# An LSTM and graph kernel's last half: one fp32 mix product, earlier x products, ScalarE normalization of the half before, and new instruction orders

## What was changed

The last half's back becomes a fifth stream (l) of the planned orders. Its two x products stand ahead of the second-last half's mix products on TensorE, and its tokens stand between those mix products and the second-last half's z products. Its mix is one fp32 product per graph, of `normed` with an fp32 sum of the two parts of A_hat, and no longer waits for the fp16 split; the split is still made, for the copy of x that is kept, its low part now on VectorE behind the preparation of W2. The last `agg` pairs move to the buffer `h0T`. In the second-last half (the only wide one that has this back) the normalization moves from VectorE to ScalarE and the low part from VectorE to GpSimd. GpSimd's first split for z2 waits for the last half's low parts. All strings of ORDER are new; of these only the ends are shown, for PE, ACT, DVE and POOL in turn, and both calls of `keep_warm` and their waits are as before. The added functions `streams_of` and the semaphores' declarations are left out.

```diff
--- before.py
+++ after.py
@@ -150,13 +150,14 @@
         ops.append(("DVE", ("back", "residual", n), vector_us(BANK), [("back", "tokens", n, 1)]))
     for n in range(2):
         ops.append(("DVE", ("back", "stats", n), 2 * vector_us(2 * P), [("back", "residual", n)]))
-    ops.append(("DVE", ("back", "moments"), 0.08, [("back", "stats", 1)]))
-    ops.append(("POOL", ("back", "rstd"), 1.62, [("back", "moments")]))
+    ops.append(("DVE", ("back", "moments"), 0.16 if wide else 0.08, [("back", "stats", 1)]))
+    ops.append(("POOL", ("back", "rstd"), 1.95 if wide else 1.62, [("back", "moments")]))
     for n in range(2):
-        ops.append(("DVE", ("back", "normed", n), 1.02, [("back", "rstd")]))
+        ops.append(("ACT" if wide else "DVE", ("back", "normed", n), 1.4 if wide else 1.02, [("back", "rstd")]))
         ops.append(("ACT", ("back", "normed_high", n), scalar_us(BANK, 0) + 0.04, [("back", "normed", n)]))
     for n in range(2):
-        ops.append(("DVE", ("back", "normed_low", n), vector_us(BANK), [("back", "normed_high", n)]))
+        ops.append(("POOL" if wide else "DVE", ("back", "normed_low", n), 1.2 if wide else vector_us(BANK),
+                    [("back", "normed_high", n)]))
     for n in range(2):
         for i in range(4):
             after = [("back", "normed_low", n)] + ([("back", "mixed_low", 0)] if n and not wide else [])
@@ -170,6 +171,33 @@
         ops.append(("DVE", ("back", "z_stats", n), vector_us(BANK), [("back", "z_stored", n)]))
     return ops
 
+
+def last_stage():
+
+    ops = [("PE", ("last", "x", n), 0.86, [(LSTM_JOBS[-1], "act", "g") if n else ("mix1", "low", 1)]) for n in range(2)]
+    for n in range(2):
+        ops.append(("PE", ("last", "tokens", n), 0.50, [(LSTM_JOBS[-1], "low")]))
+        ops.append(("DVE", ("last", "stats", n), 0.67, [("last", "tokens", n)]))
+        ops.append(("DVE", ("last", "moments", n), 0.21, []))
+        ops.append(("POOL", ("last", "rstd", n), 1.1 + 0.2 * (n == 0), [("last", "moments", n)]))
+        ops.append(("DVE" if n else "ACT", ("last", "normed", n), 1.3, [("last", "rstd", n)]))
+    return ops
...
+def extra_needs(q, op):
+    if op == ("last", "moments", 0): return [(q - 1, ("back", "rstd"))]
+    if op == ("last", "rstd", 0): return [(q - 1, ("back", "normed", 1))]
+    if op in (("last", "normed", 0), ("last", "normed", 1)): return [(q - 1, ("back", "z", 3))]
+    return []
...
+        "ooooeeeeeoooooeoooobeeoooboooooeeooeeeebeeeeoooeeebeeeeeooeeoooooooobbbboooooooooooooooooooollbbbbbb"
+        "bbllbbbb",
...
+        "oeeooeeoooooooeeeeeooooeeebboooeebooeeeeooooeeboeoooboeeboooooeeebeeooooeeebeeoooooooooobbooobboobbb"
+        "bbbl",
...
+        "oeboooeebeooooooeeebeeoeoooeeebeeeooobobobobboooooooooooobbllllbbblb",
...
+        "bbbbbbbbll",
...
+        last_ahat = mixed[:, 0, 0:P]
...
@@ -518,6 +548,11 @@
             both = rows[:, n, :].bitcast(F16)
             return both[:, 0:BANK], both[:, BANK:2 * BANK]
 
+        def last_agg(n):
+
+            both = h0T[:, n, :].bitcast(F16)
+            return both[:, 0:BANK], both[:, BANK:2 * BANK]
+
         def front_to(g, h, n):
             return back_bank if paired(g, h) and n == 1 else front_bank
 
@@ -672,27 +707,44 @@
             pool.wait_ge(sem_degree, 4)
             nc.gpsimd.tensor_tensor(small[:, 3:4], small[:, 2:3], neg_half[:, 0:1], ALU.pow).then_inc(sem_setup_pool, 1)
 
+            def row_shift(u, at):
+
+                return nc.gpsimd.tensor_tensor(mean_rstd[u][:, at], minus_mean[u][:, at], rstd[u][:, at], ALU.mult)
+
             def emit(op, g, h):
-                wait(pool, ("back", "moments"), g, h)
-                signal(nc.gpsimd.tensor_tensor(rstd[0][:], veps[0][:], neg_half[:], ALU.pow), op, h)
+                if op[0] == "last":
+                    n = op[2]
+                    at = slice(4 * n, 4 * n + 4)
+                    if n == 0:
+                        wait(pool, ("back", "normed", 1), g, 0)
+                    pool.wait_ge(last_moments, 2 * n + 2)
+                    nc.gpsimd.tensor_tensor(rstd[0][:, at], veps[0][:, at], neg_half[:, at], ALU.pow).then_inc(last_rstd, 1)
+                    if n == 0:
+                        pool.wait_ge(last_rstd, 1)
+                        row_shift(0, at).then_inc(last_shift, 1)
+                    return
+                if op == ("back", "rstd"):
+                    wait(pool, ("back", "moments"), g, h)
+                    ins = nc.gpsimd.tensor_tensor(rstd[0][:], veps[0][:], neg_half[:], ALU.pow)
+                    if wide(g, h):
+                        ins.then_inc(wide_rstd, 1)
+                        pool.wait_ge(wide_rstd, 1)
+                        ins = row_shift(0, slice(0, GB))
+                else:
+                    n = op[2]
+                    wait(pool, ("back", "normed_high", n), g, h)
+                    ins = nc.gpsimd.tensor_tensor(part(n, 1), normed[:, n, :], part(n, 0), ALU.subtract)
+                signal(ins, op, h)
 
             run(pool, "POOL", emit)
-
-            def row_shift(u, at):
-
-                return nc.gpsimd.tensor_tensor(mean_rstd[u][:, at], minus_mean[u][:, at], rstd[u][:, at], ALU.mult)
-
-            for n in range(2):
-                at = slice(4 * n, 4 * n + 4)
-                pool.wait_ge(last_moments, 2 * n + 2)
-                nc.gpsimd.tensor_tensor(rstd[0][:, at], veps[0][:, at], neg_half[:, at], ALU.pow).then_inc(last_rstd, 1)
-                if n == 0:
-                    pool.wait_ge(last_rstd, 1)
-                    row_shift(0, at).then_inc(last_shift, 1)
+            wait(pool, (LSTM_JOBS[-1], "low"), GROUPS - 1, 1)
+            nc.gpsimd.tensor_tensor(last_ahat, ahatT_hi, ahatT_lo, ALU.add).then_inc(sem_last_ahat, 1)
+
             pool.wait_ge(sem_bn1, 2)
             nc.gpsimd.tensor_tensor(small[:, 6:8], small[:, 4:6], neg_half[:, 0:2], ALU.pow).then_inc(sem_bn1_pow, 1)
 
 
+            pool.wait_ge(last_parts, 2)
             for c in range(CHUNKS // TURN):
                 split, relus = turn_order(c)
                 for k, m in enumerate(split):
@@ -750,12 +802,28 @@
                     lstm_product(op, g, h)
                 elif op[0] == "back":
                     back_product(op, g, h)
+                elif op[0] == "last":
+                    last_product(op, g, h)
                 else:
                     front_product(op, g, h)
                 if op == ("mix1", "product", 1, 3) and isinstance(g, int) and (g, h) == (0, 0):
                     pe.wait_ge(sem_setup, 2)
                     mm(setup_bank[:, 0:P], adj_sb[:], scratch[:, 1, P:2 * P], start=True, stop=True
                        ).then_inc(sem_setup_pe, 1)
+
+            def last_product(op, g, h):
+                _, what, n = op
+                if what == "x":
+                    wait(pe, (LSTM_JOBS[-1], "act", "g") if n else ("mix1", "low", 1), g, h)
+                    mm(last_row_bank[n][:], ident[:], x_front[:, n, :], start=True, stop=False, skip_group_check=True)
+                else:
+                    wait(pe, (LSTM_JOBS[-1], "low"), g, h)
+                    for b in range(4):
+                        to = last_row_bank[n][:, b * P:(b + 1) * P]
+                        mm(to, h_hi[1][:, :, 4 * n + b], ident16[:], start=False, stop=False, skip_group_check=True)
+                        ins = mm(to, h_lo[1][:, :, 4 * n + b], ident16[:], start=False, stop=(b == 3),
+                                 skip_group_check=True)
+                    ins.then_inc(last_tokens, 1)
 
             def front_product(op, g, h):
                 stage, _, n, i = op
@@ -899,29 +967,20 @@
             run(pe, "PE", emit)
 
 
-            wait(pe, ("mix1", "low", 1), GROUPS - 1, 1)
-            for n in range(2):
-                if n:
-                    wait(pe, (LSTM_JOBS[-1], "act", "g"), GROUPS - 1, 1)
-                mm(last_row_bank[n][:], ident[:], x_front[:, n, :], start=True, stop=False, skip_group_check=True)
-            wait(pe, (LSTM_JOBS[-1], "low"), GROUPS - 1, 1)
-            for n in range(2):
-                for b in range(4):
-                    to = last_row_bank[n][:, b * P:(b + 1) * P]
-                    mm(to, h_hi[1][:, :, 4 * n + b], ident16[:], start=False, stop=False, skip_group_check=True)
-                    ins = mm(to, h_lo[1][:, :, 4 * n + b], ident16[:], start=False, stop=(b == 3), skip_group_check=True)
-                ins.then_inc(last_tokens, 1)
             wait(pe, ("back", "z_stats", 3), GROUPS - 1, 0)
             keep_warm(warm_bank, STAY_WARM)
             for n in range(2):
-                pe.wait_ge(last_parts, n + 1)
+                pe.wait_ge(last_normed[n], 1)
+                if n == 0:
+                    pe.wait_ge(sem_last_ahat, 1)
                 for i in range(4):
-                    ins = mix_rows(last_mix_bank[n], n, i)
+                    at = slice(i * P, (i + 1) * P)
```

(157 more changed lines are left out.)

## The program it belongs to

```python
# L0: two graph layers, then four LSTMs over windows of p = 1..4 nodes
h = relu(einsum('ts,bsh->bth', adj, x @ Wg0 + bg0))
h = relu(einsum('ts,bsh->bth', adj, h @ Wg1 + bg1))
for p in range(1, 5):
    nw = T // p
    wins = h[:, :nw * p].reshape(B * nw, p, H)
    last = lstm_last(Wih[p-1], Whh[p-1], bih[p-1], bhh[p-1], wins)   # last hidden state
    h = h.at[:, arange(nw) * p + p - 1].set(last.reshape(B, nw, H))
x = layernorm(x + h)                       # per row of 128
# L1: normalized adjacency, two linear layers with a batch norm over all rows behind each
A_hat = (adj + I) * dinv[:, None] * dinv[None, :]
agg = einsum('nm,bmd->bnd', A_hat, x)
r = relu(batchnorm(agg @ W1.T + b1, g1, be1))          # 256 channels
out = batchnorm(r @ W2.T + b2, g2, be2)
x = layernorm(x + out)
```

## The kernel as it stood

| what | value |
|---|---|
| median of 3 runs | 787.16 us |
| profiled execution: its own time | 785.19 us |
| its span | 783.4 us |
| mean granted TensorE clock | 0.995 |
| TensorE (PE) busy | 751.3 us, 96% |
| VectorE (DVE) busy | 714.3 us, 91% |
| ScalarE (ACT) busy | 611.4 us, 78% |
| GpSimd (POOL) busy | 90.5 us, 12% |

### Profiler output for the unedited kernel

One profiled execution on the slowest core, in us unless ns is written; L12 is line 12 of the kernel. 1 busy time (PEld: TensorE's weight loads), 2 busy tenths in 40 slices (PEclk: granted clock), 3 DMA queues, 4 the chain that ended last, 5 costly groups with the idle time before them and its releaser, 6 DMA issues.

```text
span 783.4 us, 15460 instructions
## 1 busy us (share of the span) xinstructions
PE 751.3 (96%) x5092; PEld 522.3 (67%) x5092; DVE 714.3 (91%) x1663; ACT 611.4 (78%) x1221; POOL 90.5 (12%) x111
## 2 busy tenths in 40 slices
PE   8999999999999999999999999999999898999874
PEld 6677777777677767776777677767766475444542
DVE  5888989899999999999999999999999999788898
ACT  4778687878787887787887878787868686599597
POOL 0000100000000000000000000000000100168462
PEclk9999999999999999999999999999999999999998
DMA  6000010100101010101010101010000011044356
GB/s 206 27 28 28 0 48 36 45 37 28 55 29 55 27 54 27 54 27 54 27 54 27 54 27 54 27 55 24 31 28 28 1 36 47 28 160 163 108 190 240
DMA packets 17694, 44.46 MB, mean 57 GB/s; under 512 B 2032, under 2 KB 3184, under 8 KB 17520
## 3 DMA queue, kind: packets, MB, share of 16 engines
q1 hardware_dynamic: 17504, 43.81, 15.6%
q10 hardware_dynamic: 144, 0.07, 0.0%
HBM read 27.09 MB, written 16.78 MB: 56 GB/s over the span
## 4 chain that ended last, share of the span: by engine, by line
PE 83%; DVE 12%; DMA 2%; ACT 1%; POOL 1%; issue 0%; DVEq 0%; SPq 0%
PE gate_bank L872 15%; PE gate_bank L873 15%; PE gate_bank L887 6%; PE gate_bank L897 6%; PE gate_bank L949 5%; PE front_bank L776 3%; PE front_bank L793 3%; PE front_bank L787 3%; PE front_bank L781 3%; PE gate_bank L880 3%; PE gate_bank L856 3%; PE gate_bank L857 2%; PE gate_bank L858 2%; DVE gate_i L1473 2%; PE back_bank L836 2%; PE back_bank L838 2%
## 5 line engine op out<-in xcount | busy, mean ns | idle before, releaser
L872 PE MATMUL gate_bank<-h_hi,w_hi 128*128 128x256 f16 (+2 forms) x528 | 162.0, 307 | 3.0 <-ACT gate_o L1043 1.3
L873 PE MATMUL gate_bank<-h_hi,w_lo 128*128 128x256 f16 (+2 forms) x528 | 161.7, 306 | 0.0
L1043 ACT ACTIVATE gate_i<-gate_bank,lstm_bias 128x512 f32<-128x512 f32 (+2 forms) x176 | 100.1, 569 | 35.9 <-PE gate_bank L897 22.6
L1043 ACT ACTIVATE gate_o<-gate_bank,lstm_bias 128x512 f32<-128x512 f32 (+2 forms) x176 | 99.8, 568 | 22.3 <-PE gate_bank L897 17.5
L887 PE MATMUL gate_bank<-h_lo,w_hi 128*128 128x256 f16 (+2 forms) x384 | 115.8, 301 | 0.0
L872 PE MATMUL gate_bank<-s_hi,w_hi 128*128 128x256 f16 (+2 forms) x384 | 112.6, 302 | 2.4 <-DVE s_hi L1320 2.2
L873 PE MATMUL gate_bank<-s_hi,w_lo 128*128 128x256 f16 (+2 forms) x384 | 112.5, 301 | 0.0
L1049 ACT ACTIVATE gate_f<-cell 128x512 f32<-128x512 f32 (+2 forms) x176 | 89.6, 511 | 26.2 <-DVE cell L1303 13.5
L1306 DVE SCALAR_TENSOR_TENSOR gate_f<-gate_o,gate_f 128x512 f32<-128x512 f32 (+2 forms) x176 | 93.9, 537 | 13.6 <-ACT gate_f L1049 12.8
L1043 ACT ACTIVATE gate_g<-gate_bank,lstm_bias 128x512 f32<-128x512 f32 (+2 forms) x176 | 99.8, 567 | 3.6 <-PE gate_bank L858 2.4
L897 PE MATMUL gate_bank<-s_lo,w_hi 128*128 128x256 f16 (+2 forms) x384 | 101.9, 302 | 0.0
(11 more groups left out here) (276 smaller groups left out, 1771.7 us busy)
## 6 DMA issues: line engine op xcount, KB each, us to landing
x_kept<-normed_parts SPq DMA_DIRECT2D x16, 512.0 KB, 2.6
z<-x_kept SPq DMA_DIRECT2D x16, 512.0 KB, 3.8
rows_sb<-in_x SPq DMA_DIRECT2D x15, 512.0 KB, 3.3
x_front<-in_x SPq DMA_DIRECT2D x15, 512.0 KB, 4.4
out<-z SPq DMA_DIRECT2D x15, 512.0 KB, 3.1
z<-in_wr SPq DMA_DIRECT2D x1, 1536.0 KB, 6.8
x_front<-in_x SPq DMA_DIRECT2D x2, 256.0 KB, 3.1
out<-z SPq DMA_DIRECT2D x2, 256.0 KB, 2.8
```

The costliest lines, as they stand in the source:

```text
L872: mm(dst, w[0], v[0], start=start, stop=False)
L873: mm(dst, w[1], v[0], start=False, stop=False)
L1043: ins = activation(acts[gate][h][:, 0:n], gate_bank[h][bank_of(job, gate)][:, 0:n], ACT.Tanh if gate == "g" else ACT.Sigmoid, bias=lstm_bi ...
```

## On the chip

New time over old: 1.0026, so close to no change.

The changed kernel took 788.9 us (median of 16 runs, 787.41 to 790.34) against 785.95 us of the kernel before in the same comparison (785.43 to 788.22, 16 runs): ratio 1.0026, 95% interval 1.0017 to 1.0036. It is slower. The profiled execution took 789.21 us, with a span of 787.4 us; that of before had a span of 783.4 us.

A forecast was written before the change was run, and what follows sets the result against it. The prediction took the last half's back, last LSTM step to last z product, as the bound: 680.2 instead of 677.61 us, 2.6 later, less about 1.0 from TensorE's idle time, sum +1.6: 788.8 us, range 785.2 to 790.6.

The forecast's parts named there:

- The products leave their shadow: Last half's back: 18 warming products, hidden before, start after the fourth z statistic at 671.3 us, on the chain to 675.2.
- The slower engines in the second-last half: Second-last half: ScalarE normalization about 1.5 us per four graphs, GpSimd splits 1.16 each; second mixed low part 665.4, not 662.6.
- The warming products' own length: On the chain ahead of the last half's mix: the 18 warming products take 3.9 us.
- The gain from new orders and a less loaded VectorE: Between 600 and 661 us: 3.4 us less VectorE work and new orders give back about 1.0 of TensorE's 6 idle us.
- The z2 phase kept its length: Behind the last z product: z2 keeps its length, as only one product of its first turn needs the low parts.

## Looking back

### Why the prediction was right, and which terms of it missed

**The main cause.** The changed kernel was slower (788.9 against 785.95 us, ratio 1.0026) because TensorE's 18 warming products (products of no use, issued to keep its clock up) came to stand on the chain. They are issued behind a wait for the second-last half's fourth z statistic. Before, that statistic ended at 666.25 us, ahead of the tokens, and the products ran from 667.34 to 671.39 beside the row statistics and ended 1.2 us ahead of the mix; in the changed kernel VectorE had the last half's statistics and one of its normalizations to do ahead of it, and it ended at 670.79. (No run tried an order in which it comes sooner.) The products then filled 670.83 to 676.58 us, while the rows for the mix had been ready at 670.17. With the same 18 products issued ahead of the wait the kernel took 784.7 us, without them 784.3 us: by the medians the place of these products cost 4.2 to 4.6 us, the fall of the clock with it, more than the whole excess. With the products out of the way the rest of the change made the kernel 1.3 to 1.7 us faster than the kernel before (785.98 us).

**The products leave their shadow: right.** The prediction had the fourth statistic at 671.3 us and the products whole on the chain behind it. It came at 670.79: the statistics and the normalization ahead of it took 5.5 us in a row where the sum had 5.9. The second mixed low part of the second-last half, which heads VectorE's row of work, was put at 665.4 us and ended at 665.30. What follows the products, from the mix to the last z product, was put at 5.0 us and took 5.1 (676.58 to 681.65).

**The slower engines in the second-last half: near in size, small in effect.** ScalarE was put at about 1.5 us for the normalization of four graphs and took 1.65, where VectorE took 1.03 to 1.07, and GpSimd 1.16 us for a low part where VectorE took 0.69. The Trainium skill, page "ScalarE: Activation LUTs", section "What ACT_TABLE_LOAD costs", gives about 280 ns and 0.833 ns per element for an activation with one pointer operand, 93 ns for a further one, and an overlap of 93 ns; four of 128 elements with two such operands are 1.64 us by that, an estimate which this trace bears out for rows that lie in SBUF (1.65 us); the last half's four, read from PSUM, took 1.50. But the last LSTM step ended only 0.4 us later than before (664.10 against 663.70). With this normalization put back on VectorE the kernel took 791.0 us, not less: the recurrence waited for VectorE, the last LSTM step ended 0.6 us later still, TensorE, whose next products wait for that step, fell idle for 2.2 us, and its clock fell. The move was thus not what made the changed kernel slower.

**The warming products' own length: missed.** The sum had 3.9 us, their time at the full clock. They took 5.75 us in the profiled execution, since the granted clock was 0.51 from 671.6 to 675.1 us, behind 2.9 us of idle TensorE. Of the 4.0 us between the two spans 1.9 are this. The idle stretch could be read from the diff: the products that had kept TensorE busy were made to wait, so what stood before them had to be idle. With the products ahead of the wait TensorE stood idle for only 0.6 us between 664.8 and 681.5 us, and the clock stayed at 1.00.

**The gain from new orders and a less loaded VectorE: missed.** The prediction took 1.0 us off for them. In the two traces the state that the last half's second-last step reads came at 652.01 against 651.96 us, so 650 us of other orders gave nothing that these executions show. TensorE is busy for all but about 1.7 of the 540 us between 60 and 600 us in the kernel before. The prediction counted on its idle time from 600 to 661 us: that was 6.2 us before and still 5.9 us after. At the next state the changed kernel was 0.6 us behind (656.66 against 656.06), at the end of the last step 0.4 us.

**The two misses had opposite signs.** The sum was +2.6 us for the chain, less 1.0. Measured on the last z product it was +4.0 us (677.61 to 681.65): +2.2 without the clock and +1.9 by the clock. The predicted 788.8 us stands 0.1 us from the median of 788.9, but that closeness is in part luck: a term of 1.0 us that did not come and one of 1.9 us that was not there partly cancel, and the kernel before measured 786.0 us in this comparison, 1.2 us under the 787.16 us from which the sum was made. The kernel's excess by the medians is 3.0 us, by the ratio 2.0 us (0.0026 of 786), and 1.6 us was forecast. Both kernels' 16 runs lie in two groups, the kernel before's at 785.4 to 786.4 us (ten) and 787.1 to 788.2 us (six, among them the three behind 787.16), so a difference of medians depends on which group each median falls in: from the shorter group of the one to that of the other it is 1.6 us (785.9 to 787.5).

**The z2 phase kept its length: right.** From the end of the last z product to the end it took 105.8 us in both traces, although GpSimd's first split there now waited for the last half's low parts, which VectorE ended at 686.5 us.

### What to carry to other kernels

Work put in to keep an engine's clock up is free only while it has a shadow to stand in, and what gives it its place is the wait in front of it. When a change moves the producer of that wait to a later place in its engine's order, or makes the chain beside it shorter, look at the filler first: here it should be issued before the wait, into a bank that nobody reads. Price an idle stretch of TensorE at its length and, on top of it, at the clock that the work behind it may lose.

### What the runs showed of the hardware that was not expected

- The granted clock fell behind idle stretches of TensorE of 1.8 to 5.2 us, and mostly only after TensorE had begun to work again: 1.3 us after the restart behind 2.2 us of idle time (at 666.0 us, with the normalization back on VectorE), 0.8 us behind 2.9 us (at 671.6 us, the changed kernel), 1.3 us behind 2.9 us (at 672.2 us, the warming products left out), 1.5 us behind 1.8 us (at 738.5 us, the kernel before without these products). Behind 2.7 us it fell at the restart (672.9 us, the normalization back again), and with 5.2 us within the idle stretch, at 670.3 us. It was then at half, 1.2 instead of 2.4 GHz, for 3.3 to 3.5 us, although TensorE was busy throughout in the first four cases; only behind the 5.2 us did it stay there longer, to 677.1 us. The Trainium skill, page "TensorE: Matmul & The Clock Gate", section "What's actually happening", calls the clock's level binary; the windows agree, with 0.50 and 1.00 and mixed values only where a window holds both.
- The length of the idle stretch does not settle it: the same stretch of 1.8 us in the z2 phase was followed by a fall in one trace and by none in the five others, where the clock stayed at 1.00.
- A fall cost 1.8 to 1.9 us where the work at half clock stood on the chain with its whole length: 18 products of 512 columns took 5.75 and 5.67 us instead of 3.88. The kernel before without these products lost 2.0 us by its median, and its trace holds two falls.
- The changed kernel's 16 runs lie in two groups: seven at 787.4 to 788.0 us with a mean granted clock of 0.995 to 0.997, and nine at 788.9 to 790.3 us with 0.992 to 0.994. The gap is about the price of one fall, and the profiled execution is of the second group. That the first group had no such fall fits, but no trace of it was taken, so it stays open. The kernel before has two such groups too, and its one trace, of 785.19 us, shows no fall before TensorE's last product.
